# Tile numbers packed four to a word, and the second attention's first rows, indices and squares placed beside the typed layer's tiles

### What is the reference?

```python
x = _layernorm(x + _L0_gnn_ref(x, src, dst, ...))   # attention with 8 heads, then a feed-forward block
x = _layernorm(x + _L1_gnn_ref(edge_index, x))      # normalised sum over the neighbours
x = _layernorm(x + _L2_gnn_ref(x, node_type_5, edge_type_5, src, dst, ...))  # typed linear, attention with 4 heads
x = _layernorm(x + _L3_gnn_ref(x, edge_index, ...)) # graph convolution
# the two attentions, with their own k, q, v and scores:
smax = jax.ops.segment_max(scores, dst, num_segments=n)
sexp = jnp.exp(scores - smax[dst])
ssum = jax.ops.segment_sum(sexp, dst, num_segments=n)
a = sexp / ssum[dst]
msgs = v[src] * a[:, :, None]
ft2 = jax.ops.segment_sum(msgs, dst, num_segments=n).reshape(n, D)
```

### What was edited?

At the start VectorE packs the numbers of four steps' tiles into one integer, 5 bits each, in units of 128 (`tile_words`). TensorE loads 16 such words for four groups at a time and unpacks 16 numbers for each group with a shift and a mask. In the second part, ScalarE issues the first two source rows and copies the first two index columns before the typed layer's tiles, and makes the squares of both rows tile by tile between those tiles; the relu, the following rows and the rest of the loop stay as they were. `minus_node` moves to a buffer of its own and is made earlier; the memsets ahead of the second attention cover only the parts that are read.

```diff
-            def tiles_of(g):
-                _, values = nc.values_load_multi_w_load_instructions(tile_at[0:1, g * GS:(g + 1) * GS], engines=[mybir.EngineType.PE], min_val=0, max_val=(NT - 1) * 128,
-                                                                     skip_runtime_bounds_check_because="a sum of 128s, one for each tile of nodes before this one")
-                return values
+            def words_of(g):
+
+                _, words = nc.values_load_multi_w_load_instructions(tile_words[0:1, g * (GS // 4):(g + 4) * (GS // 4)], engines=[mybir.EngineType.PE], min_val=0, max_val=32 ** 4 * 128 - 1,
+                                                                    skip_runtime_bounds_check_because="four numbers of tiles below 32, as 128s")
+                return words
+
+            def tiles_of(g, words):
+                words = words[(g % 4) * (GS // 4):(g % 4 + 1) * (GS // 4)]
+                return [nc.s_assert_within((words[s // 4] >> (5 * (s % 4))) & (31 * 128), 0, (NT - 1) * 128,
+                                           skip_runtime_bounds_check_because="a sum of 128s, one for each tile of nodes before this one") for s in range(GS)]
...
             for g in range(GROUPS):
                 more = g + 1 < GROUPS
                 if more:
-                    tiles_at = tiles_of(g + 1)
+                    if (g + 1) % 4 == 0:
+                        words = words_of(g + 1)
+                    tiles_at = tiles_of(g + 1, words)
                 pe.wait_ge(FS["scored"], 2 * (g + 1))
...
-                v.scalar_tensor_tensor(tile_at[:, cols], ps[bank_count][:, 0:THALF], -128.0, step_of[:, cols], ALU.mult, ALU.add)
+                done(v.scalar_tensor_tensor(tile_at[:, cols], ps[bank_count][:, 0:THALF], -128.0, step_of[:, cols], ALU.mult, ALU.add))
+
+                tiles, words = tile_at[0:1, cols], slice(q * (THALF // 4), (q + 1) * (THALF // 4))
+                v.scalar_tensor_tensor(tile_pairs[0:1, 0, words], tiles[:, 1::4], 32.0, tiles[:, 0::4], ALU.mult, ALU.add)
+                done(v.scalar_tensor_tensor(tile_pairs[0:1, 1, words], tiles[:, 3::4], 32.0, tiles[:, 2::4], ALU.mult, ALU.add))
+                v.scalar_tensor_tensor(tile_words[:, words], tile_pairs[0:1, 1, words], 1024.0, tile_pairs[0:1, 0, words], ALU.mult, ALU.add)
...
+            act.wait_ge(LS["rows_kept"], 32)
+            act.wait_ge(*event("V:x x1"))
+            for b in range(2):
+                row_of(b, b)
+            for b in range(2):
+                nc.scalar.copy(index_cols[b], src_lanes[:, b * J:(b + 1) * J]).then_inc(S[f"index{b}"], 1)
+
             def residual(t, b):
                 act.wait_ge(TS["typed"]["first"], t + 1)
                 nc.scalar.copy(R[:, t, :], product_in[b][2][:, 0:D]).then_inc(TS["typed"]["second"], 1)
+                for b in range(2):
+                    act.wait_ge(S[f"row{b}"], 16)
+                    last = apart_from(t, b)
+                    if t == NT - 1:
+                        last.then_inc(S["apart"], 1)
...
-            act.wait_ge(LS["rows_kept"], 32)
-            act.wait_ge(S["ready0"], 1)
             for b in range(2):
-                row_of(b, b)
-            for b in range(2):
-                choose(b, b, 0)
+                chosen(b, b, 0)
             put(0, 0)
-            for b in range(2):
-                nc.scalar.copy(index_cols[b], src_lanes[:, b * J:(b + 1) * J]).then_inc(S[f"index{b}"], 1)
...
-            v.tensor_scalar(minus_node, node_f[:, :], -1.0, None, ALU.mult)
-            for b in range(2):
-                told(v.memset(run[b], 0.0), S[f"ready{b}"], 1)
-                told(v.memset(weighted, 0.0), S[f"free{b}"], 1)
+            told(v.memset(run[0][:, 0:w], 0.0), S["ready0"], 1)
+            told(v.memset(run[1][:, 0:w], 0.0), S["ready1"], 1)
+            told(v.memset(run[1][:, J * w:(J + 1) * w], 0.0), S["free0"], 1)
+            told(v.memset(edge_scores[:, 0, :], 0.0), S["free1"], 1)
```

More of the change, by code:

```diff
@@ L266, in gnn_kernel @@
         step_valid = part.take([THALF])
+        tile_pairs = part.take([2, ST // 4])
         part = Zone(hot.rearrange("p s n -> p (s n)"))
@@ L355, in gnn_kernel @@
         chosen_by = [part.take([NT, 128]) for b in range(2)]
-        minus_node = part.take([NT])
         H_rows = part.take([NT, HXW])
@@ L390, in gnn_kernel @@
         node_f = sb("node_f", [128, NT])
+        minus_node = sb("minus_node", [128, NT])
         tiles_past = sb("tiles_past", [128, NT])
+        tile_words = sb("tile_words", [1, ST // 4], I32)
         smaller = sb("smaller", [128, 128], BF16)
@@ L939, in _, with row_of, apart_from @@
             act.wait_ge(*event("V:x x1"))
+            S, H = LS, H2
+            def row_of(step, b):
+                nc.scalar.dma_start(src_row[b], view(src_rows_d[bass.ds(step, 1), :], "o e -> (o e)").partition_broadcast(128)).then_inc(S[f"row{b}"], 16)
+            def apart_from(t, b):
+                return nc.scalar.activation(chosen_by[b][:, t, :], src_row[b], ACT.Square, bias=minus_node[:, t:t + 1])
+            act.wait_ge(LS["rows_kept"], 32)
[4 more added lines that the diff above has]
+                nc.scalar.copy(index_cols[b], src_lanes[:, b * J:(b + 1) * J]).then_inc(S[f"index{b}"], 1)
             def residual(t, b):
@@ L948, in _, with chosen @@
             turned_tiles(TS["typed"], residual, normed_x1)
[L951 to L961, removed]
+            def chosen(step, b, use):
                 act.wait_ge(S["apart"], use * 2 + b + 1)
@@ L965, in choose @@
                 nc.scalar.activation(flat, flat, ACT.Relu, bias=ones[:, 0:1], scale=-1.0).then_inc(S["chosen"], 1)
+            def choose(step, b, use):
+                act.wait_ge(S[f"row{b}"], 16 * (use + 1))
+                for t in range(NT):
+                    last = apart_from(t, b)
+                last.then_inc(S["apart"], 1)
+                chosen(step, b, use)
             def put(b, use):
@@ L1180, in group_sums @@
                     mm.then_inc(FS["summed"], 1)
-            tiles_at = tiles_of(0)
+            words = words_of(0)
+            tiles_at = tiles_of(0, words)
             for q in range(4):
@@ L2015, in gcn_sum @@
                         count(X, ts)
+            done(v.tensor_scalar(minus_node[:, :], node_f[:, :], -1.0, None, ALU.mult))
             gcn_sum(0)
```

### What did one profiled run look like?

One profiled execution on the slowest core, in us unless ns is written; L12 is line 12 of the kernel. 1 busy time (PEld: TensorE's weight loads), 2 busy tenths in 40 slices (PEclk: granted clock), 3 DMA queues, 4 the chain that ended last, 5 costly groups with the idle time before them and its releaser, 6 DMA issues. The chain is left out here.

```text
span 3160.3 us, 42393 instructions
## 1 busy us (share of the span) xinstructions
PE 1864.1 (59%) x13118; PEld 1533.9 (49%) x13118; DVE 2093.0 (66%) x4786; ACT 1381.6 (44%) x3306; POOL 1667.9 (53%) x1762
## 2 busy tenths in 40 slices
PE   1676766665655556354549954555555555551795
PEld 0465665554655555254434434555545555551343
DVE  2367688887777787388990074777777777776304
ACT  1333244443443444123530026777777777772102
POOL 0475577777666665500001235777777777774021
PEclk6778788887786787577989986777777777775898
DMA  3654456666555554300344412343334334332552
GB/s 89 212 169 150 141 192 202 200 201 204 176 183 164 182 181 162 100 1 23 125 176 181 153 45 85 116 127 116 115 117 127 115 116 122 122 115 74 185 212 59
DMA packets 198177, 437.51 MB, mean 138 GB/s; under 512 B 52730, under 2 KB 98952, under 8 KB 197912
## 3 DMA queue, kind: packets, MB, share of 16 engines
q1 hardware_dynamic: 118274, 260.92, 22.5%
q0 software_dynamic: 68992, 168.64, 19.8%
q10 hardware_dynamic: 10774, 6.13, 0.8%
HBM read 272.91 MB, written 162.63 MB: 138 GB/s over the span
## 5 line engine op out<-in xcount | busy, mean ns | idle before, releaser
L709 POOL DMA_INDIRECT zone<-kv_d,T_ends x830 | 788.9, 951 | 455.4 <-issue 243.1
L747 POOL DMA_INDIRECT zone<-h_d,zone x744 | 702.2, 944 | 253.3 <-issue 216.1
L1362 PE MATMUL ps<-zone 128*128 128x132 f32 x3150 | 511.8, 339 | 456.8 <-ACT zone L965 456.8
L1362 PEld LDWEIGHTS ps<-zone 128*128 128x128 f32 x3150 | 499.5, 250 | 469.1 <-ACT zone L965 448.1
L960 ACT ACTIVATE zone<-zone 128x128 f32<-128x128 f32 x1600 | 473.3, 387 | 9.6 <-DMA zone<-src_rows_d 9.6
L1096 PE MATMUL ps<-R,zone 128*128 x1664 | 325.3, 366 | 61.7 <-DVE zone L1673 54.1
L1339 PE MATMUL ps<-zone 128*128 128x512 bf16 (+1 forms) x1500 | 308.5, 368 | 89.4 <-DVE zone L1993 73.2
L1096 PEld LDWEIGHTS ps<-R,zone 128*128 128x128 f32 x1664 | 295.8, 271 | 71.6 <-issue 68.4
L734 POOL DMA_INDIRECT sums_d<-hb,sum_to_i x40 | 38.8, 969 | 507.1 <-ACT hb L935 498.0
L1179 PE MATMUL ps<-zone 128*128 128x136 f32 x1664 | 268.2, 316 | 27.6 <-DVE zone L1706 7.4
L1339 PEld LDWEIGHTS ps<-zone 128*128 128x128 bf16 x1500 | 142.2, 99 | 249.7 <-DVE zone L1993 89.8
(11 more groups left out here) (470 smaller groups left out, 3049.0 us busy)
## 6 DMA issues: line engine op xcount, KB each, us to landing
zone<-adj_d SPq DMA_DIRECT2D x18, 3200.0 KB, 11.1
parts_d<-zone SPq DMA_DIRECT2D x104, 544.0 KB, 3.2
state_att<-zone SPq DMA_DIRECT2D x62, 884.0 KB, 3.8
zone<-labels_d SPq DMA_DIRECT2D x52, 512.0 KB, 6.0
adj_d<-zone SPq DMA_DIRECT2D x46, 400.0 KB, 2.4
zone<-kv_d,T_ends POOLq DMA_INDIRECT x830
zone<-h_d,zone POOLq DMA_INDIRECT x744
adj_d<-X SPq DMA_DIRECT2D x14, 400.0 KB, 4.0
```

What stands on the lines that cost most here:

```text
L709: nc.gpsimd.indirect_dma_start(out=ring_slots[:, h % RING, at, :], out_offset=None, in_=kv_d, in_offset=bass.IndirectOffsetOnAxis(ap=edge_ ...
L747: nc.gpsimd.indirect_dma_start(out=gathered[b][:, j * w:(j + 1) * w], out_offset=None, in_=table, in_offset=bass.IndirectOffsetOnAxis(ap=i ...
L1362: mm = nc.tensor.matmul(chosen_in[b], chosen_by[b][:, t, :], H_rows[:, t, 0:D + H2], start=(t == 0), stop=(t == NT - 1))
```

### How long did it take before?

| | |
|---|---|
| time before, median of 3 | 3170.49 us (3163.48 to 3170.57) |
| the profiled execution | 3162.16 us, its span 3160.3 us |
| busy: PE, DVE, ACT, POOL | 1864.1, 2093.0, 1381.6, 1667.9 us |
| granted clock of TensorE, mean | 0.783 |
| gathers of the first attention, L709 | 830 at 951 ns, 455.4 us idle before them, 243.1 of it issue |
| gathers of the second attention, L747 | 744 at 944 ns, 253.3 us idle before them, 216.1 of it issue |
| score transpose of a group, L1193 | 52 at 436 ns, the first at 135.3 us, the last at 1262.9 us |
| squares of the second attention, L960 | 1600 at 387 ns, 1897.8 to 2859.9 us |

### What was expected?

The prediction took register loads ahead of the score transpose, and partly gathers, to bound the first attention, and gathers the second attention's loop. Its sum was 43 + 24 - 2 = 65 us gained, giving 3105 us, range 3065 to 3147.

### Did it help?

Run time went down by 2.8%.

| | before | after |
|---|---|---|
| median | 3168.26 us (3163.48 to 3170.57, 4 runs) | 3079.07 us (3074.55 to 3088.16, 4 runs) |
| ratio, 95% interval | | 0.9724 (0.9696 to 0.9752) |
| the profiled execution, its span | 3162.16, 3160.3 us | 3088.16, 3086.4 us |
| first and last score transpose | 135.3, 1262.9 us | 135.7, 1205.7 us |
| x ready for the typed layer (end of the last operation on `mean`) | 1835.8 us | 1781.0 us |

The kernel is 89 us faster; the profiled execution after is the slowest of its four, so the two traces show 74 us of that. They gain 57 us by the last score transpose. 55 of these are left when x is ready. The first gather of `h_d` begins 78.7 us earlier, so the second attention's begin is worth another 24. The gathers give 4 back, and the end comes 73.9 us earlier.

What follows compares the result with a forecast made beforehand.

Steps and rivals of the forecast that it cites:

- The transpose gated by the register load: First attention: loading 16 register values takes some 5.7 us and holds each group's score transpose back by 3.1 us.
- Three groups of four save 2.4 us: First attention: three groups wait for scores alone, the fourth loses about 2 us; 1.3 us a group, 68, taken as 43.
- 32 unpacking operations at 1.6 to 3 us: TensorE's queue, first attention: an estimate for unpacking 16 values by shift and mask, from 51 ns per semaphore instruction.
- Gathers limit a part of the first attention: First attention: 16 gathers at 1.25 us fill 20 us of a group of about 22, so 43 of 68 us arrive.
- Second attention, 24 us from an earlier first gather of `h_d`: First gather waited 26.81 us for the index copy; starting near 1894 gains 24 us, with typed tiles perhaps 2 us longer.
- Strongest way to the other side: First attention: a shift or mask takes 0.2 us, unpacking 6.4 us, time about 3250 us; chance of slower 0.06.
- The new VectorE operations at the start: Kernel start: the small added VectorE operations cost 2 us.

### Why was the prediction right, and which term was mis-sized?

The main cause of the gain is that the score transpose no longer stands behind the loading of registers: the time that it stood behind issue fell from 194.5 to 1.7 us. With the packed tile numbers alone the kernel took 3103.9 us against 3167.4, 63.5 of the 89 us; with only the second attention's rows, indices and squares made earlier it took 3144.3 us, 23.1.

The loads got out of the way for two reasons, and the prediction knew one. There are 13 of them instead of 52. And the packed words, in a buffer of their own, begin at a multiple of 16 bytes, so that a load of 16 registers takes 1.1 us instead of 5.8. With the packed words moved 12 bytes off, the changed kernel's loads took 6.1 us and it 3101.2 us: it gained 66 us with slow loads, and the address is worth the other 22.

The address alone does more than both. With 13 unused words put ahead of the old buffer, nothing packed and 52 loads left, all 52 loads took 1.1 us and the kernel 3076.2 us against 3167.4, which is 91 us. So packing is a loss once the loads are fast: 28 us.

The change can therefore be added up in two ways from the runs. Starting with the address: fast loads -91 us, packing and unpacking +28, the second attention -23, together some -87. Starting with the packing: fewer, still slow loads -43 (the 66 less the 23; not run by itself), the address -22, the second attention -23, together -88. 89 were measured.

- **The transpose gated by the register load: right.** VectorE's wait behind the transpose fell from 150.3 to 8.6 us, and GpSimd's wait for ring slots from 110.4 to 53.2.
- **Three groups of four save 2.4 us, the fourth, loading and unpacking, loses 2; that is 68 us over 52 groups, 43 after the gathers' limit: the mis-sized term.** The packed tile numbers alone were worth 63.5 us. The step that failed is that the price of a load, 5.7 us for 16 values, was carried over to the 16 packed words. It measured 1.1 us, because of their first address, and the loading groups were hardly held up: 1.7 us of issue ahead of all transposes together. With slow loads the forecast of 3105 us is close to the measured 3101.2, but that is luck in part: the sum took 25 us off for the gathers and nothing for the unpacking between the products.
- **32 unpacking operations at 1.6 to 3 us ahead of the transpose: wrong place.** There are 28 a group, and one takes 36 ns, but they stand at their uses, between the expansion's products, where the prediction had no cost. At a granted clock of 1.00 they lengthen the time from one step's product to the next from 223 to 308 ns. Two such operations at each use, put into the kernel with aligned numbers and nothing packed, brought its gain from 91 down to 63 us and raised VectorE's waits for those products from 10.0 to 37.2 us.
- **Gathers limit a part of the first attention: right for a part.** From score transpose 18 to 27, counted from 0, the kernel before took 176.9 us (539.0 to 715.9) and the one after 181.0 (520.7 to 701.7), some 20 us a group in both, the pace of 16 gathers of 1.25 us. The gain lies before that (transposes 0 to 18, 403.7 to 384.9 us) and behind it (27 to 51, 547.0 to 504.0 us). Whether the gathers took the 25 us that the sum gave them is not shown.
- **Second attention, 24 us from an earlier first gather of `h_d`: right.** Alone it measured 23 us. The typed layer's tiles were not lengthened (first to last of H_rows 47.8 us before, 47.4 after), though from the normalisation to the first of them it took 1.2 us more. The wait ahead of the gathers, for `hr_d` to be stored, became 1.8 us longer (2.94 us after, 1.15 before).
- **Strongest way to the other side, a register operation of 0.2 us: did not come.** It took 0.036 us. The new VectorE operations at the start, put at 2 us, moved the first score transpose by 0.4 us.

The Trainium skill, page "SBUF — State Buffer", section "Operand start alignment", states that an int32 operand in SBUF must start at a multiple of 4 bytes, and adds that this is about legality, not speed. The runs agree that such starts are allowed: loads of 16 registers ran at every multiple of 4 bytes that was tried. They took 4.9 to 6.4 us at the starts that are not multiples of 16 bytes, and 1.1 us at those that are.

### What carries over to other kernels?

When a change replaces an instruction that is costly, ask what made it costly before giving credit to the smaller count: here the trace had one group of 16-register loads at 5.8 us, and an edit that only moved their first address was worth as much as the whole rewrite. On this chip, put numbers that TensorE loads into registers at a multiple of 16 bytes. Register arithmetic is cheap by itself, at 36 ns, but look where it lands in the program: ahead of products that another engine waits for, 1664 such operations cost 28 us. And look at the granted clock before reading a median of matrix products: here 275 and 418 ns were two levels of the clock and not two kinds of work. Aligned loads without packing, together with the second attention's earlier begin, were not tried; by the sum of the runs, 3076 - 23, that would be about 3053 us, an estimate.

### What did the runs show of the hardware?

- A load of 16 registers of TensorE out of SBUF took 1.10 to 1.11 us at starts 0, 16, 32 and 48 bytes past a multiple of 64, and 4.9 to 6.4 us at the twelve other multiples of 4. It was the start and not the buffer that decided: the median was 1.105 us out of the large shared buffer (52 loads, start moved to a multiple of 64) and 6.07 us out of the small one at an offset of 12 (13 loads).
- Register additions, shifts and masks in TensorE's queue took 36 ns each (median). One or two ahead of each step's product made the median time from product to product 308 to 309 ns instead of 223 at a granted clock of 1.00; at 0.50 it was 427 ns with and without them.
- A record of these products took 275 ns at a granted clock of 1.00 and 421 ns at 0.50 (medians), in the kernel before as in those with register operations.
- Not isolated: four of the first gathers of the second attention took 1.42 to 1.88 us instead of 0.95 while VectorE ran its 7.03 us of scans. In the kernels where those gathers begin only after the scans, the longest of all 744 was 0.96 to 0.98 us.
